# Routed experts: a ring of eight, gathers three turns ahead of the compute, and ahead of the addition on POOL

## The chip, the cores and the metric
The kernel runs on one core of a Trainium2 chip. The metric is the device time of one launch in microseconds (us); smaller is better. Before the change it is 7984.45 us, the median of 3 runs (7981.56 to 7990.22).

A core has a tensor engine (TensorE, PE; its weight loads are listed apart as PEld), a vector engine (VectorE, DVE), a scalar engine (ScalarE, ACT), a general engine (GpSimd, POOL) and a queue that only issues transfers (SyncE, SP). Each runs its own instructions in order, and they meet at semaphores. Transfers run on 16 DMA engines.

## What is computed
The program is two transformer-like layers on 8 x 1024 tokens of 256 values. The change touches one part of the first layer's second half, a mixture of experts:

```python
scores = softmax(xf @ gate_w.T)                      # 64 experts, 8192 tokens
_, idx = top_k(scores + gate_b, 6)
# each expert takes its first 128 chosen tokens
h  = silu(einsum('ecd,eid->eci', xb, w1)) * einsum('ecd,eid->eci', xb, w3)
yb = einsum('eci,edi->ecd', h, w2)                   # inner width 176
y  = zeros_like(xf).at[tok].add(contrib * wf[:, None])
z  = silu(xf @ ws1.T) * (xf @ ws3.T) @ ws2.T         # the shared expert, every token
return y + z
```

Everything is float32. Ahead of it stand attention and the routing; behind it a two-way state-space layer and a second mixture of experts. Those parts are not touched.

## The kernel before
The function `experts` treats the 64 routed experts one per *turn*. Into the same turns it mixes the second half of the shared expert: 8 blocks of 512 tokens, one block in every 8 turns (`PER` = 8). The first half of the shared expert has been done by the stage ahead.

For one routed expert the steps are these, each on its engine:

- SP loads the two weight tiles (`weights`, L1010 and L1011) into a ring of `RING` slots.
- POOL copies the expert's column of token numbers (L1031), waits for that copy, and issues an indirect transfer that gathers 128 rows of 320 values (L1034) into `xg`, a ring of `RING` slots.
- TensorE transposes the rows (`turn`, L1057), VectorE copies the result out (`turned`, L1158).
- TensorE makes the hidden product of 16 matmuls (`hidden`, L1068); ScalarE applies Silu to one half (`gates`, L1121), VectorE multiplies by the other (`hidden`, L1163).
- TensorE makes the output of 4 matmuls (`out`, L1077); VectorE weights it into `yb` (`weighted`, L1171).
- POOL issues an indirect transfer that adds the 128 rows to the result in memory (`add`, L1040). Two experts may share a token, so each addition waits until the one before it has landed.

The shared work of a block sits at fixed turns of its eight. The rows come in at turn 0 (SP's `load`, L1015). Two sets of four transposes stand in turns 1 and 2 (L1086, copied by ScalarE at L1128). Four hidden products stand in turns 3 to 6 (L1097, with ScalarE's L1135 and VectorE's L1178). The shared output stands in turn 7: two halves of 16 matmuls (L1109). Its one bank is emptied by VectorE (L1185) between the halves and after them. SP's `store` (L1019) in turn 7 waits for that, and SP is in order, so the weight loads that follow wait too.

The order on each engine is written out by `staged`: it takes a list of pairs (lag, step), and in turn e it emits each step for expert e - lag, in the order of the list, and then the shared work of that turn. TensorE has hidden of e-1, transposes of e, output of e-2. VectorE has hidden of e-1, copy of e, weighting of e-2. POOL has the addition of e-3 and behind it the gather of e. The first eight turns are written out, then comes a loop over blocks, then the last turns without shared work.

Slots come free like this: the weights of expert e wait until the output of e-4 has been made (`y_full`), and a gather waits until the addition of e-4 has landed (`added`), which on POOL the addition ahead of it has already waited for. All of the waits in question are `alone`: a wait and a no-op on the issuing engine, so that what stands behind it waits as well.

Of the kernel before, what the change touches and what calls it, by code (L numbers as in the profile page):

```python
# [19 lines left out]
ALU = mybir.AluOpType  # L20
# [3 lines left out]
P = 128  # L24
NB, T, D = 8, 1024, 256
# [33 lines left out]
def need(eng, sem, value):  # L59

    if not (isinstance(value, int) and value <= 0):
        eng.wait_ge(sem, value)
# [529 lines left out]
NE, TOPK, CAP = 64, 6, 128  # L592
# [6 lines left out]
NBLK = N // BLK  # L599
EARLY = NBLK // 2  # L600
# [338 lines left out]
def experts(nc, sem, io, x1, y, moe, vals):  # L939


    RING, PER = 4, NE // (NBLK - EARLY)
    with ExitStack() as ctx:
        sb = lambda name, shape, dt=F32: ctx.enter_context(nc.sbuf_tensor("ex_" + name, shape, dt))
        pb = lambda name, shape: ctx.enter_context(nc.psum_tensor("ex_" + name, shape, F32))
# [5 lines left out]
        xg = sb("xg", [P, RING, ROW])  # L951
        xT = sb("xT", [P, 2, DC, P])
        sil, hT = sb("sil", [HC, 2, 2, P]), sb("hT", [HC, 2, 2, P])
        yb = sb("yb", [P, RING, D])
        ws1, ws3, ws2 = sb("ws1", [P, DC, SHID]), sb("ws3", [P, DC, SHID]), sb("ws2", [HC, 4, D])
        xc, xsT, yo = sb("xc", [P, 4, D]), sb("xsT", [P, DC, BLK]), sb("yo", [P, 4, D])
        ssil, shT = sb("ssil", [HC, BLK]), sb("shT", [HC, 4, BLK])
# [7 lines left out]
        idx_ok, added = sem("ex_idx_ok"), sem("ex_added")  # L965
# [9 lines left out]
        def staged(eng, stages, beside):  # L975


            most = max(lag for lag, _ in stages)

            def turn(e, at, s):  # L980
                q, i = at % RING, 2 * s + at // RING
                for lag, stage in stages:
                    if not isinstance(e, int) or 0 <= e - lag < NE:
                        stage(e - lag, (q - lag) % RING, i + (q - lag) // RING)
                if at in beside and (not isinstance(e, int) or e < NE):
                    beside[at](s)

            for e in range(PER):
                turn(e, e, 0)
            with eng.Fori(1, NE // PER) as s:  # L990
                for at in range(PER):
                    turn(PER * s + at, at, s)
            for e in range(NE, NE + most):
                turn(e, e % PER, e // PER)

        with nc.Block() as block:
# [27 lines left out]
            @block.gpsimd  # L1024
            def _(pool):
                alone(pool, tokT_ok, 1)

                def gather(e, q, i):

                    alone(pool, added, 16 * (e - RING + 1))  # L1030
                    nc.gpsimd.tensor_copy(idx[:, q], tokT[:, e:e + 1] if isinstance(e, int) else tokT[:, bass.ds(e, 1)]  # L1031
                                          ).then_inc(idx_ok, 1)
                    alone(pool, idx_ok, e + 1)
                    nc.gpsimd.indirect_dma_start(xg[:, q], None, x1, bass.IndirectOffsetOnAxis(ap=idx[:, q], axis=0)  # L1034
                                                 ).then_inc(gathered[q], 16)

                def add(e, q, i):
                    alone(pool, yb_ok, e + 1)
                    alone(pool, added, 16 * e)
                    nc.gpsimd.indirect_dma_start(moe, bass.IndirectOffsetOnAxis(ap=idx[:, q], axis=0), yb[:, q], None,  # L1040
                                                 compute_op=ALU.add).then_inc(added, 16)

                staged(pool, [(3, add), (0, gather)], {})
                alone(pool, added, 16 * NE)

            @block.tensor
            def _(pe):
                pe.wait_ge(loaded, 16 * 4)
                pe.wait_ge(tok_ok, 1)
                nc.tensor.transpose(ps_i[:, 0:NE], tok[:, :], ident[0:NE, 0:NE]).then_inc(tokT_full, 1)  # L1050
                pe.wait_ge(shared_in, 16 * 3)

                def turn(e, q, i):
                    pe.wait_ge(gathered[q], 16 * i + 16)
                    need(pe, t_out, e)
                    for k in range(DC):
                        last = nc.tensor.transpose(ps_t[:, P * k:P * k + P], xg[:, q, P * k:P * k + P], ident[:, :])  # L1057
                    last.then_inc(t_full, 1)

                def hidden(e, q, i):  # L1060
                    pe.wait_ge(w_in[q], 32 * i + 32)
                    pe.wait_ge(t_out, e + 1)
                    need(pe, h_ok, e)
                    for m in range(2):
                        for c in range(2):
                            for k in range(DC):
                                at = HID * m + HC * c
                                last = nc.tensor.matmul(ps_h[:, P * (2 * m + c):P * (2 * m + c) + P],  # L1068
                                                        w13[:, q, k, at:at + HC], xT[:, q % 2, k, :],
                                                        start=(k == 0), stop=(k == DC - 1))  # L1070
                    last.then_inc(h_full, 1)

                def out(e, q, i):
                    pe.wait_ge(h_ok, e + 1)
                    need(pe, yb_ok, e)
                    for c in range(2):
                        last = nc.tensor.matmul(ps_y[:, 0:D], hT[:, q % 2, c, :], w2[:, q, c, :], start=(c == 0), stop=(c == 1))  # L1077
                    last.then_inc(y_full, 1)

                def shared_turn(k):  # L1080
                    def step(s):
                        if k == 0:
                            pe.wait_ge(x_in, 16 * s + 16)
                        need(pe, st_out, DC * s + k)
                        for t in range(4):
                            last = nc.tensor.transpose(ps_st[:, P * t:P * t + P], xc[:, t, P * k:P * k + P], ident[:, :])  # L1086
                        last.then_inc(st_full, 1)
                    return step

                def shared_hidden(c):  # L1090
                    def step(s):
                        if c == 0:
                            pe.wait_ge(st_out, DC * s + DC)
                        need(pe, sh_ok, 4 * s + c)
                        for m, w in enumerate((ws1, ws3)):
                            for k in range(DC):
                                last = nc.tensor.matmul(ps_sh[:, m, :], w[:, k, HC * c:HC * c + HC], xsT[:, k, :],  # L1097
                                                        start=(k == 0), stop=(k == DC - 1))
                        last.then_inc(sh_full, 1)
                    return step  # L1100

                def shared_out(s):
                    pe.wait_ge(sh_ok, 4 * s + 4)
                    for b in range(2):
                        need(pe, z_ok, 2 * s + b)
                        for t in range(2):
                            tok = P * (2 * b + t)
                            for c in range(4):
                                last = nc.tensor.matmul(ps_sz[:, D * t:D * t + D], shT[:, c, tok:tok + P], ws2[:, c, :],  # L1109
                                                        start=(c == 0), stop=(c == 3))  # L1110
                        last.then_inc(z_full, 1)

                staged(pe, [(1, hidden), (0, turn), (2, out)],
                       {1: shared_turn(0), 2: shared_turn(1), **{3 + c: shared_hidden(c) for c in range(4)}, 7: shared_out})

            @block.scalar
            def _(act):
# [13 lines left out]
                def shared_gate(c):  # L1131
                    def step(s):
# [2 lines left out]
                        nc.scalar.activation(ssil[:, :], ps_sh[:, 0, :], ACT.Silu).then_inc(ssil_ok, 1)  # L1135
                    return step

                staged(act, [(1, gates)],
                       {1: shared_turn(0), 2: shared_turn(1), **{3 + c: shared_gate(c) for c in range(4)}})

            @block.vector
            def _(dve):
# [23 lines left out]

                def weighted(e, q, i):
                    dve.wait_ge(y_full, e + 1)
                    need(dve, added, 16 * (e - RING + 1))
                    weight = xg[:, q, D + e:D + e + 1] if isinstance(e, int) else xg[:, q, bass.ds(D + e, 1)]  # L1170
                    nc.vector.tensor_scalar(yb[:, q], ps_y[:, 0:D], weight, None, ALU.mult).then_inc(yb_ok, 1)  # L1171

                def shared_gate(c):
                    def step(s):
                        dve.wait_ge(ssil_ok, 4 * s + c + 1)
                        if c == 0:
                            need(dve, z_full, 2 * s)
                        nc.vector.tensor_tensor(shT[:, c, :], ssil[:, :], ps_sh[:, 1, :], ALU.mult).then_inc(sh_ok, 1)  # L1178
                    return step
# [5 lines left out]
                        nc.vector.tensor_tensor(yo[:, 2 * b:2 * b + 2, :], ps_sz[:, :].rearrange("p (t n) -> p t n", t=2),  # L1185
                                                xc[:, 2 * b:2 * b + 2, :], ALU.add).then_inc(z_ok, 1)

                staged(dve, [(1, hidden), (0, turned), (2, weighted)], {**{3 + c: shared_gate(c) for c in range(4)}, 7: sums})
DI, NS, DR, TAPS = 2 * D, 16, 16, 4
IC = DI // P  # L1190
CW = 512
# [1199 lines left out]
```

## Time and profile before
| | |
|---|---|
| median of 3 runs | 7984.45 us |
| the profiled execution | 8010.1 us |
| its span | 8008.3 us |
| TensorE busy in the span | 6521.5 us (81%) |
| VectorE | 5126.3 us (64%) |
| POOL | 4264.0 us (53%) |
| ScalarE | 3401.2 us (42%) |
| mean granted clock of TensorE | 0.865 |

The profile is of one execution, and its time is a little above the median of the runs. The busy time of an engine is a sum over all stages, and each stage has its own limit. So the reader should go to the stretch of the changed part and ask there which wait ends last. The granted clock is the share of TensorE's full speed: 1.0 is 2.4 GHz, 0.5 is 1.2 GHz, and a mean between them says how the stretch is divided between these two levels. In the timeline the bracket behind a row says how long the engine stood idle before it and what ended that.

### The profile page before, as it was taken

The page shows a single profiled execution, that of the slowest core. Times are in us where ns is not written, and L with a number is a line of the kernel's source. Part 1 is how long each engine was busy: PE and PEld are TensorE (multiplying, and loading weights), DVE is VectorE, ACT ScalarE, POOL GpSimd, SP SyncE. Part 2 cuts the span into 40 slices and gives each one's busy share as a digit, 9 for nine tenths or more (in the row PEclk, how much of TensorE's full clock was granted, in tenths as well). Part 3 has the DMA queues.
Part 4 walks back from the last instruction along what each step waited for, and adds up shares of the span by engine and source line. Part 5 has one row for each costly group of instructions (what it writes and reads, how often), then busy time and mean ns, then how long its engine had stood idle before and what let it go on. Part 6 is the DMA issues. An engine that isn't in the chain of part 4 may idle for free. (4 is left out here: it accounts for less than half of the span.)

```text
span 8008.3 us, 93210 instructions
## 1 busy us (share of the span) xinstructions
PE 6521.5 (81%) x25353; PEld 3056.9 (38%) x25353; DVE 5126.3 (64%) x6712; ACT 3401.2 (42%) x5974; POOL 4264.0 (53%) x2638
## 2 busy tenths in 40 slices
PE   7899988986877758788887878878788787489997
PEld 3444444434455522222222223223223222356665
DVE  6666666645611129889798897989989899511113
ACT  1344444442000026666565665656656565111111
POOL 4212222200022229888798887978979799133333
PEclk8999999997777778888888888879889888689999
DMA  4223332204143333333343342333334333222224
GB/s 88 56 53 65 65 66 59 58 21 129 37 105 86 99 84 87 86 96 93 73 99 81 98 104 71 89 84 97 97 80 107 77 86 75 90 66 58 48 58 108
DMA packets 416601, 636.80 MB, mean 80 GB/s; under 512 B 62534, under 2 KB 227718, under 8 KB 413766
## 3 DMA queue, kind: packets, MB, share of 16 engines
q1 hardware_dynamic: 377110, 569.68, 28.5%
q0 software_dynamic: 38960, 60.97, 4.1%
q8 instruction: 220, 3.60, 0.2%
q14 instruction: 311, 2.55, 0.1%
HBM read 489.85 MB, written 147.10 MB: 80 GB/s over the span
## 5 line engine op out<-in xcount | busy, mean ns | idle before, releaser
L1550 POOL TENSOR_TENSOR ss_h<-ss_h,ss_C 128x1024 f32<-128x1024 f32 x1024 | 2388.9, 2361 | 380.4 <-DVE ss_h L1733 231.9
L1604 ACT ACTIVATE ss_ps_e<-ss_dtr,ss_A 128x512 f32<-128x512 f32 x2048 | 1391.8, 688 | 1175.5 <-DVE ss_h L1733 1076.9
L1733 DVE TENSOR_TENSOR_SCAN ss_h<-ss_ps_e,ss_hs,ss_h 128x512 f32<-128x512 f32 x1024 | 1235.8, 1263 | 42.1 <-ACT ss_ps_e L1604 42.1
L1733 DVE TENSOR_TENSOR_SCAN ss_h<-ss_ps_e,ss_h 128x512 f32<-128x512 f32 x1024 | 1172.7, 1202 | 18.8 <-ACT ss_ps_e L1604 18.8
L403 ACT ACTIVATE at_pt<-at_psT 128x512 f32<-128x512 f32 (+3 forms) x1536 | 711.8, 490 | 1060.4 <-PE at_psT L575 797.2
L1801 PE MATMUL ss_ps_y<-ss_h,ss_sel 128*32 128x512 f32 x4096 | 1067.5, 670 | 47.1 <-POOL ss_h L1550 47.0
L1718 DVE TENSOR_TENSOR ss_h<-ss_ps_r,ss_B 128x2048 f32<-128x2048 f32 x384 | 872.2, 2271 | 358.6 <-PE ss_ps_r L1787 242.1
L457 DVE TENSOR_REDUCE at_mx<-at_ring 128x1 f32<-128x512 f32 (+3 forms) x1536 | 783.5, 551 | 212.8 <-PE at_ring L548 130.6
L1787 PE MATMUL ss_ps_r<-ss_dtu,ss_rep 128*128 128x512 f32 x768 | 489.2, 723 | 496.4 <-DVE ss_h L1718 310.2
L1558 POOL TENSOR_TENSOR ss_h<-ss_dur,ss_B 128x1024 f32<-128x1024 f32 x256 | 599.1, 2365 | 32.3 <-PE ss_ps_y L1801 19.8
L1801 PEld LDWEIGHTS ss_ps_y<-ss_h,ss_sel 128*32 128x32 f32 x4096 | 237.2, 122 | 905.8 <-issue 727.2
L545 PE MATMUL at_ring<-at_Ks,at_Qs 96*128 96x512 bf16 (+3 forms) x1536 | 517.6, 352 | 61.6 <-DVE at_mx L457 49.8
L572 PE MATMUL at_psT<-at_Qs,at_Ks 99*128 99x512 bf16 (+3 forms) x1536 | 526.7, 346 | 46.5 <-ACT at_pt L403 20.5
L2185 POOL DMA_INDIRECT acc<-ce_yb,ce_idx x128 | 202.5, 1582 | 534.6 <-DVE ce_yb L2264 515.1
L2244 ACT ACTIVATE ce_hT<-ce_ps_h 128x512 f32<-128x512 f32 x256 | 152.9, 597 | 770.0 <-PE ce_ps_h L2220 770.0
L1846 PE MATMUL ss_ps_a<-ss_upad,ss_convd 128*128 128x512 f32 x1024 | 458.2, 595 | 6.1 <-ACT ss_sz L1665 5.7
L2232 PE MATMUL ce_ps_y<-ce_w,ce_hT 128*128 128x256 f32 x2048 | 451.4, 381 | 1.4 <-ACT ce_hT L2244 1.4
L2220 PE MATMUL ce_ps_h<-ce_xT,ce_w 128*128 128x512 f32 x1024 | 446.8, 594 | 0.0
L1787 PEld LDWEIGHTS ss_ps_r<-ss_dtu,ss_rep 128*128 128x128 f32 x768 | 139.6, 210 | 777.8 <-DVE ss_h L1718 423.2
L2232 PEld LDWEIGHTS ce_ps_y<-ce_w,ce_hT 128*128 128x128 f32 x2048 | 387.7, 191 | 56.6 <-ACT ce_hT L2244 3.0
L572 PEld LDWEIGHTS at_psT<-at_Qs,at_Ks 99*128 99x128 bf16 x1536 | 151.3, 99 | 506.9 <-ACT at_pt L403 345.3
L348 POOL TENSOR_SCALAR at_ve<-at_mv 128x8 f32<-128x8 f32 x16 | 3.3, 204 | 639.2 <-DVE at_mv L491 364.7
(240 smaller groups left out, 9425.4 us busy)
## 6 DMA issues: line engine op xcount, KB each, us to landing
ss_dtr<-ss_scr_dt SPq DMA_DIRECT2D x512, 256.0 KB, 4.8
ss_B<-ss_scr SPq DMA_DIRECT2D x128, 256.0 KB, 5.1
ss_scr_dt<-ss_upad SPq DMA_DIRECT2D x128, 256.0 KB, 2.0
ss_dur<-ss_scr_du SPq DMA_DIRECT2D x512, 64.0 KB
ss_C<-ss_scr SPq DMA_DIRECT2D x256, 128.0 KB, 5.9
at_scr<-at_parts SPq DMA_DIRECT2D x32, 768.0 KB, 3.9
at_Qs<-at_scr SPq DMA_DIRECT2D x192, 128.0 KB, 4.7
at_Ks<-at_scr SPq DMA_DIRECT2D x192, 128.0 KB, 7.2
```

Of the source, the lines that this page charges most:

```text
L403: nc.scalar.activation(pt[:, o // 4 % PTB, h, 0:hi - lo], psT[:, o % STB, 0:hi - lo], ACT.Exp, scale=HD ** -0.5).then_inc(exp_done, 1)
L457: nc.vector.tensor_reduce(mx[:, h, qt, ck:ck + 1], R[:, 0:w], AX, ALU.max).then_inc(ring_free, 1)
L545: last = nc.tensor.matmul(R[:, 0:hi - lo], Qs[0:KS, c, h, P * qt:P * qt + P], Ks[0:KS, c, h, lo:hi], start=True, stop=not diagonal)
L572: last = nc.tensor.matmul(psT[:, bank, 0:hi - lo], Ks[0:KM, c, 4 * g + h, P * j:P * j + P], Qs[0:KM, c, 4 * g + h, lo:hi], start=True, sto ...
L1550: nc.gpsimd.tensor_tensor(x, x, C4[:, 2 * half:2 * half + 2], ALU.mult).then_inc(S["g_ok"], 1)
L1558: nc.gpsimd.tensor_tensor(h[:, ring(s, G), 2 * half:2 * half + 2], dur[:, :].unsqueeze(1).broadcast_to([P, 2, CW]), B4[:, s % 2, 2 * half: ...
L1604: nc.scalar.activation(ps_e[:, m % E], dtr[:, k % 2, G % GB], ACT.Exp, scale=A[:, d, G, n:n + 1]).then_inc(S["exp_ok"], 1)
L1718: nc.vector.tensor_tensor(h[:, ring(s, G)], ps_r[:, :].unsqueeze(1).broadcast_to([P, QN, CW]), B4[:, s % 2], ALU.mult).then_inc(S["bu_ok"], 1)
L1733: nc.vector.tensor_tensor_scan(x, ps_e[:, m % E], x, hs[:, G, n:n + 1] if s % CH else 0.0, ALU.mult, ALU.add).then_inc(S["h_ok"], 1)
L1787: nc.tensor.matmul(ps_r[:, :], rep[:, g, :], dtu[:, s % 2, c], start=True, stop=True).then_inc(S["rep_full"], 1)
L1801: last = nc.tensor.matmul(ps_y[rows, :], sel[:, :], h[:, ring(s, g), n], start=False, stop=(n == QN - 1))
L2232: last = nc.tensor.matmul(ps_y[:, half, D * j:D * j + D], hT[:, q % 2, c, tok:tok + P], w2[:, e, c, :], start=(c == 0), stop=(c == FC - 1))
```

## The change
The ring of weights, token numbers and gathered rows gets eight slots instead of four (`RING` = 8), and the ring of weighted results keeps four (`YRING`). In POOL's turn the gather of expert e now stands first, and the addition of e-4 behind it; before, the addition of e-3 stood first. On TensorE, ScalarE and VectorE the steps are shifted by two turns: transposes and copy belong to e-2, hidden and gates to e-3, output and weighting to e-4. So an expert is gathered two turns earlier in relation to its transposes than before, and by its place ahead of the addition some part of a third. The shared work stays in its turns. Two turns more are needed behind the last block on the compute engines, one more on POOL.

```diff
-    RING, PER = 4, NE // (NBLK - EARLY)
+    RING, YRING, PER = 8, 4, NE // (NBLK - EARLY)
...
-        yb = sb("yb", [P, RING, D])
+        yb = sb("yb", [P, YRING, D])
...
             def turn(e, at, s):
-                q, i = at % RING, 2 * s + at // RING
+                q, i = at % RING, PER // RING * s + at // RING
...
-                    nc.gpsimd.indirect_dma_start(moe, bass.IndirectOffsetOnAxis(ap=idx[:, q], axis=0), yb[:, q], None,
+                    nc.gpsimd.indirect_dma_start(moe, bass.IndirectOffsetOnAxis(ap=idx[:, q], axis=0), yb[:, q % YRING], None,
                                                  compute_op=ALU.add).then_inc(added, 16)
 
-                staged(pool, [(3, add), (0, gather)], {})
+                staged(pool, [(0, gather), (4, add)], {})
...
-                staged(pe, [(1, hidden), (0, turn), (2, out)],
+                staged(pe, [(3, hidden), (2, turn), (4, out)],
...
-                staged(act, [(1, gates)],
+                staged(act, [(3, gates)],
...
-                    need(dve, added, 16 * (e - RING + 1))
+                    need(dve, added, 16 * (e - YRING + 1))
...
-                    nc.vector.tensor_scalar(yb[:, q], ps_y[:, 0:D], weight, None, ALU.mult).then_inc(yb_ok, 1)
+                    nc.vector.tensor_scalar(yb[:, q % YRING], ps_y[:, 0:D], weight, None, ALU.mult).then_inc(yb_ok, 1)
...
-                staged(dve, [(1, hidden), (0, turned), (2, weighted)], {**{3 + c: shared_gate(c) for c in range(4)}, 7: sums})
+                staged(dve, [(3, hidden), (2, turned), (4, weighted)], {**{3 + c: shared_gate(c) for c in range(4)}, 7: sums})
```

## Rows read from the trace of the kernel before

**Rows 1.** timeline of TensorE: start us, us busy, instruction, idle before it
```profile
2209.48 0.66 PE L1057 MATMUL ex_ps_t<-ex_ident,ex_xg 128*128 128x128 f32 x2 [8.94 <-DMA ex_xg<-x,ex_idx]
```

**Rows 2.** timeline of all engines, end of the stage
```profile
2857.50 1.03 PE L1077 MATMUL ex_ps_y<-ex_w,ex_hT 88*128 88x256 f32 x4
...
2859.92 1.57 POOL L1040 DMA_INDIRECT moe<-ex_yb,ex_idx  x1 [16.23 <-DVE ex_yb L1171]
...
2864.50 1.55 POOL L1040 DMA_INDIRECT moe<-ex_yb,ex_idx  x1 [3.01 <-DMA moe<-ex_yb,ex_idx]
2872.53 0.10 POOL L1529 MEMSET ss_mhalf<- 128x8 f32 x1 [6.47 <-POOLq L2308]
```

**Rows 3.** waits of TensorE in the stage: us in total, times, longest
```profile
PE ex_ps_t L1057 <- DMA ex_xg<-x,ex_idx: 136.6, 53, 8.9
PE ex_ps_h L1068 <- DMA ex_w<-ew2T: 23.4, 7, 3.9
```

**Rows 4.** groups by line: busy us, mean ns, idle before and its releasers
```profile
L1109 PE MATMUL ex_ps_sz<-ex_ws,ex_shT 88*128 88x256 f32 x256 | 99.3, 571 | 6.3 <-DVE ex_yo L1185 6.3
```

**Rows 5.** busy us (instructions) of PE, PEld, DVE, ACT, POOL, clock, DMA share, GB/s
```profile
2209.40:2855.00 645.60, 487.04 (x1960) 344.84 (x1961) 114.22 (x236) 52.31 (x111) 172.66 (x184) 0.77 0.37 92
1950.00:2190.00 240.00, 219.16 (x576) 121.46 (x576) 165.22 (x109) 28.18 (x49) 0.00 (x0) 0.81 0.19 65
...
2424.20:2439.00 14.80, 14.02 (x33) 10.49 (x32) 1.17 (x2) 0.00 (x0) 2.80 (x3) 0.50 0.11 20
...
2450.00:2475.00 25.00, 15.56 (x60) 12.89 (x61) 3.56 (x8) 1.93 (x4) 5.61 (x6) 0.64 0.33 80
```

**Rows 6.** timeline of all engines, the loop through one gather
```profile
2499.59 0.48 DVE L1171 TENSOR_SCALAR ex_yb<-ex_ps_y,ex_xg 128x256 f32<-128x256 f32 x1 [0.64 <-PE ex_ps_y L1077]
...
2501.01 1.60 POOL L1040 DMA_INDIRECT moe<-ex_yb,ex_idx  x1 [4.88 <-DVE ex_yb L1171]
...
2503.61 1.00 POOL L1034 DMA_INDIRECT ex_xg<-x,ex_idx  x1 [0.79 <-POOL ex_idx L1031]
...
2506.39 0.44 PE L1057 MATMUL ex_ps_t<-ex_ident,ex_xg 128*128 128x128 f32 x2 [1.86 <-DMA ex_xg<-x,ex_idx]
```

**Rows 7.** timeline of TensorE, a turn without a wait
```profile
2479.00 1.91 PE L1068 MATMUL ex_ps_h<-ex_xT,ex_w 128*88 128x128 f32 x16
2480.99 0.44 PE L1057 MATMUL ex_ps_t<-ex_ident,ex_xg 128*128 128x128 f32 x2
2481.27 1.03 PE L1077 MATMUL ex_ps_y<-ex_w,ex_hT 88*128 88x256 f32 x4
2482.14 3.60 PE L1097 MATMUL ex_ps_sh<-ex_xsT,ex_ws 128*88 128x512 f32 x8
2485.57 1.91 PE L1068 MATMUL ex_ps_h<-ex_xT,ex_w 128*88 128x128 f32 x16
```

**Rows 8.** timeline of all engines, start of a block
```profile
2521.59 3.62 PE L1068 MATMUL ex_ps_h<-ex_xT,ex_w 128*88 128x128 f32 x16
...
2525.08 0.37 SPq L1015 DMA_DIRECT2D ex_xc<-x  x1
...
2530.70 1.00 POOL L1034 DMA_INDIRECT ex_xg<-x,ex_idx  x1 [0.79 <-POOL ex_idx L1031]
...
2536.18 0.69 PE L1057 MATMUL ex_ps_t<-ex_ident,ex_xg 128*128 128x128 f32 x2 [4.09 <-DMA ex_xg<-x,ex_idx]
```

**Rows 9.** line of the addition, its transfers
```profile
DMA to landing us min/median/max: 3.6/3.8/8.0
```

**Rows 10.** tile of the shared rows, its transfers
```profile
DMA to landing us min/median/max: 4.9/5.3/10.1
```

**Rows 11.** timeline of TensorE, a shared output at the fast level
```profile
2590.94 0.44 PE L1057 MATMUL ex_ps_t<-ex_ident,ex_xg 128*128 128x128 f32 x2 [2.06 <-DMA ex_xg<-x,ex_idx]
...
2592.08 3.62 PE L1109 MATMUL ex_ps_sz<-ex_ws,ex_shT 88*128 88x256 f32 x16
...
2600.04 1.91 PE L1068 MATMUL ex_ps_h<-ex_xT,ex_w 128*88 128x128 f32 x16
```

## The prediction

> **What bounds the kernel now.** I read the page's totals first, then TensorE's waits in the stage, then the busy time by stretch, then the timeline of single turns. TensorE is the busiest engine of the program, but that average over stages says little: the change touches only the routed experts, which run from their first transposes at 2209.5 us [rows 1] to 2872.5, where the next stage's first memset starts [rows 2]. There TensorE works in order, and the reader is to see two kinds of loss. The first is waiting: 136.6 us for gathered rows (53 waits, all on the transposes, the first of 8.9), 23.4 for weights in 7 waits [rows 3], 6.3 for VectorE between the halves of the shared output [rows 4]. The second is the clock: from 2209.4 to 2855.0 TensorE is busy 487.0 of 645.6 us at a mean granted clock of 0.77 [rows 5], so the work is 487.0 x 0.77 = 375 us at 2.4 GHz, 46.9 for each of the 8 blocks of eight turns; 112 us go to the 1.2 GHz level.
>
> The wait is a loop, shown by one turn [rows 6]: VectorE's weighting starts at 2499.59, the addition is issued at 2501.01, the gather behind it on POOL at 2503.61, and TensorE's transposes start at 2506.39. So a gather is ready 6.8 us after the weighting of the expert three before it, and TensorE has one shared and one hidden product to put beside that. A turn in which it didn't wait takes 6.57 us (2479.00 to 2485.57) at the fast level: hidden 1.99, transposes and output 1.15, shared hidden 3.43 [rows 7].
>
> **The change part by part.**
> *The gather leaves the loop.* POOL issues gather e+1 directly behind addition e-4, which follows TensorE's output of turn e; its transposes stand in turn e+3, behind two whole turns and a hidden product. The tightest place is the start of a block, where turns have no shared product. Let t = 0 be the end of the shared output. With fast turns (turn 0: 3.14; turns 1 and 2 with four shared transposes more, 0.6 at twice the two of [rows 7]) the transposes of turn 3 stand at 3.1 + 3.7 + 3.7 + 2.0 = 12.5. Turn 0's output starts at 2.3; output to addition took 2.42 (2857.50 to 2859.92) [rows 2], addition to gather 2.6 [rows 6], so the gather is issued at 7.3. One in this same place, beside the burst of weights, needed 5.5 us (2530.70 to 2536.18) [rows 8]: there at 12.8, 0.3 late. With the longest landing of an addition, 8.0 [rows 9], the next gather is later too, but turns 3 and 4 by then have 3.43 us of shared products each. So the gather waits fall from 127.7 (136.6 less the first) to between 0 and 3 us a block. The first 8.9 stays.
>
> *Weights eight deep.* The load of expert e now waits for the output of e-8. SP still stops in turn 7 at the store of the shared result, and the next block's weights stand behind it. They were used one turn later; now hidden product 8s+8 stands in turn 8s+11, over 10 us after, so the 23.4 us go. There is a cost beside them. The load of the shared rows stands behind the store and one expert's weights; it was issued at 2525.08 with a median landing of 5.3 [rows 8, 10], at 2530.4, and that is 8.8 us after the hidden product behind the shared output began (2521.59) [rows 8]. In a block of fast turns its transposes stand at 3.1 + 3.1 = 6.3. I book 2.5 us a block; the ends are 0 (a half-speed turn 0 hides it) and 3. Where it waits, it covers the late gather of turn 3, so one of the two is booked.
>
> *POOL's order.* What stands behind an addition that waits (for VectorE, or for the addition before it) is the next gather, and TensorE waits for that three turns later. POOL's own turn, addition to the end of the gather, is 3.6 us (2501.01 to 2504.61) [rows 6]. Two additions with nothing between them are 4.58 apart (2859.92 to 2864.50), the second held by the landing of the first [rows 2]. The 3.6 fit into these 4.58, so the chain of additions needs 8 x 4.58 = 37 us a block, less than TensorE, which hides it, though by less than before.
>
> *Shifted turns.* After 2209.5 the first block has five hidden products, five pairs of transposes and output, one set of shared transposes and all other shared work; what it leaves stands at the end, in four turns without shared work. There the additions are late: output 60 starts 2.3 us after the last shared output, addition 60 at 4.7, addition 63 at 4.7 + 3 x 4.58 = 18.4, and from the last addition to the next stage is 8.0 (2864.50 to 2872.53) [rows 2]. Addition 63 stood 9.5 behind the last shared output (2855.0, the end of the long stretch in [rows 5]), so the tail grows by 9.
>
> *The clock.* The turns from 2450 to 2475, with TensorE busy 15.6 of 25 us, had a mean of 0.64 [rows 5]; the turn without a wait has the spacing of the fast level. The shared output differs: one stood at 0.50 throughout with TensorE busy 14.0 of 14.8 us (2424.2 to 2439.0) [rows 5]; another, behind a wait of 2.06 us, stayed fast and took 2592.08 to 2600.04, 7.96 us [rows 11]. All eight together are busy 99.3 us [rows 4], which is two of the fast kind and six of the slow. Without waits I expect most to be entered fast and to stay so. A block at the fast level is 8 x 3.14 + 4 x 3.43 + 2 x 0.6 + 7.96 = 48.0 us, and 0.3 for turn 0, where no shared work covers VectorE's copy of the transposes: 48.3. The nearest dense work of another kind is the shared stage before (1950 to 2190), busy 219.2 of 240 us at 0.81 [rows 5]; that gives the other end, 46.9 / 0.81 = 57.9, with 1.2 of VectorE's waits 59.1. I take 2.0 us a block of slow-level loss, near the fast end, because the rows of these same turns are nearer than another stage's.
> The Trainium skill (TensorE: Matmul & The Clock Gate, section HAM oscillation) says that waits between bursts of matmuls throw the clock back, and that a fed array stays warm. The six shared outputs that were fed and slow don't agree with it; by that rule alone the 2.0 would be 0 and the time 14 us lower.
>
> **The sum**, on the profiled execution (span 8008.3, time 8010.1): a block is 48.3 + 2.5 + 2.0 = 52.8. From 2209.5: first block 13.7 + 8.0 + 0.6 + 5 x 1.99 + 5 x 1.15 = 38.0, and 2 for the slow level in which it starts; seven blocks 369.6; tail 18.4 + 8.0 = 26.4. The stage ends at 2645.5 instead of 2872.5: 227 us less, and all behind it moves unchanged. The profiled time lies 25.7 us above the median of the runs, 7984.45; the saving is taken from the median: 7757. With 48.3 a block it is 7726, with 59.1 + 2.5 = 61.6 it is 7819.
>
> **Rivals.**
> *A, the shared outputs stay slow.* Each costs 14.8 instead of 7.96, and a slow turn behind it some 2: a block of 59.6, saving 179: 7805. For it: six of eight did, and the 0.81 of the shared stage. Against: each was entered behind a wait that goes.
> *B, the additions become the bound.* They are serial; if each landed in 8.0 us instead of 3.8 [rows 9], the period is 4.58 + 4.2 = 8.8, and 64 of them take 562 us from about 2222: end 2792, saving 80: 7904. It decides from a period of 52.8 / 8 = 6.6, a landing of 5.8. For it: five sets of weights instead of three are free to go in the first turn of a block. Against: the DMA share is only 0.37 in the stage [rows 5]. The Trainium skill (DMA: Bandwidth & Descriptors, section Issuing engines are not separate DMA queues) speaks for it: whatever engine starts them, transfers share the same 16 DMA engines and interleave.
> *C, slower: the clock stays at 1.2 GHz through the stage.* A block takes 2 x 46.9 + 1.2 = 95, the end is 2209.5 + 76 + 665 + 30 = 2980: 108 us more, 8092. It decides where the mean clock falls below 0.57 (blocks of 85). For it only the slow shared output; against it every turn like [rows 7].
> *D, it doesn't do what it says:* POOL holds each gather behind a late addition, and the gather waits stay. Then 23.4 go and 9 come: 7970.
>
> **How the numbers follow.** Forecast (blocks of 48 to 56 us, 7726 to 7780) 0.55; A (to 7830) 0.30; B 0.07; C 0.03; D 0.05. The range 7715 to 7835 holds the first two and leaves the rest out. Faster or slower counts from 0.2%, 16 us, about what a measurement of this kernel can tell: faster is the forecast, A, B and half of D; slower is C; the same is the rest of D.
>
> **What would show it.** Gather waits on the transposes under 40 us and weight waits near none; about 2 us on the shared transposes once a block; shared outputs of 8 us, not 15; a mean clock of 0.9 or more (A: about 0.8); additions at least 4.6 us apart and landing under 5.8 (B: above); the last addition some 18 us after the last shared output. The prediction is wrong if the stage takes over 510 us from its first transposes, or if TensorE waits long for something not named here.

## The result and the profile after

The changed kernel takes 7766.46 us (median of 4 runs, 7730.65 to 7780.78), the kernel before, timed beside it, 7987.24: a ratio of 0.9742, 95% interval 0.9704 to 0.9779. That is 221 us less; 227 were forecast. In two later comparisons the same pair stood at 0.9724 and 0.9707 (229 and 240 us less).

The measure used from here on is the *stretch*: from the stage's first transposes to its last addition, in the profiled execution. It was 655.0 us (2209.5 to 2864.5 [rows 1, 2]) and is 414.5 now; the forecast made it 428.0 (2645.5 less the 8.0 behind the last addition, less 2209.5).

TensorE's waits in the stage (us in total, times, longest), to be held against [rows 3]; in a window from the first transposes on, which leaves out the first wait of the stage (7.3 us, now for the shared rows):

```profile
PE ex_ps_st L1086 <- DMA ex_xc<-x: 17.9, 7, 3.7
PE ex_ps_t L1057 <- DMA ex_xg<-x,ex_idx: 6.4, 6, 2.5
PE ex_ps_sz L1109 <- DVE ex_yo L1185: 6.3, 8, 0.8
PE ex_ps_h L1068 <- DVE ex_xT L1158: 2.8, 9, 0.3
```

The 127.7 us for gathered rows (136.6 less the first wait of 8.9) have become 6.4, the weights are gone from the list, and a wait for the shared rows has come, once in each of the seven full blocks. Then the long window that answers to the first of [rows 5], and the shared output that answers to [rows 4]:

```profile
2181.80:2586.30 404.50, 370.98 (x1966) 274.07 (x1967) 110.51 (x237) 52.19 (x111) 169.63 (x181) 0.97 0.60 147
```
```profile
L1109 PE MATMUL ex_ps_sz<-ex_ws,ex_shT 88*128 88x256 f32 x256 | 58.7, 382 | 6.3 <-DVE ex_yo L1185 6.3
```

TensorE now works 371 of 404.5 us at a granted clock of 0.97; before it was 487 of 645.6 at 0.77. All eight shared outputs are of the fast kind (58.7 us busy instead of 99.3). So of the 241 us by which this window is shorter some 116 are slow work that is gone (487.0 less 371.0, TensorE's busy time for the same products), and the rest was waiting.

The start of a block, timeline of all engines (start, duration, instruction, idle time before it and its releaser). The last shared output ends at 2270.30:

```profile
2271.42 0.40 SPq L1019 DMA_DIRECT2D y<-ex_yo  x1
2272.42 0.38 SPq L1010 DMA_DIRECT2D ex_w<-ew  x1
2272.99 0.44 SPq L1011 DMA_DIRECT2D ex_w<-ew2T  x1
...
2273.76 0.38 SPq L1015 DMA_DIRECT2D ex_xc<-x  x1
2274.46 0.37 SPq L1010 DMA_DIRECT2D ex_w<-ew  x1
...
2274.98 1.60 POOL L1040 DMA_INDIRECT moe<-ex_yb,ex_idx  x1 [5.89 <-DVE ex_yb L1171]
...
2280.37 0.65 PE L1086 MATMUL ex_ps_st<-ex_ident,ex_xc 128*128 128x128 f32 x4 [3.67 <-DMA ex_xc<-x]
...
2280.86 3.57 PE L1068 MATMUL ex_ps_h<-ex_xT,ex_w 128*88 128x128 f32 x16
...
2283.86 1.60 POOL L1040 DMA_INDIRECT moe<-ex_yb,ex_idx  x1 [5.29 <-DMA moe<-ex_yb,ex_idx]
...
2292.18 1.60 POOL L1040 DMA_INDIRECT moe<-ex_yb,ex_idx  x1 [4.73 <-DMA moe<-ex_yb,ex_idx]
...
2297.53 1.60 POOL L1040 DMA_INDIRECT moe<-ex_yb,ex_idx  x1 [1.76 <-DMA moe<-ex_yb,ex_idx]
```

The reader is to see three things. The shared rows are issued at 2273.76, behind the store and one expert's weights, and TensorE waits for them until 2280.37. Behind that wait the hidden product takes 3.57 us instead of 1.91: the granted clock from 2281 to 2284 is 0.50. And the additions, issued in one queue with the gathers, stand 8.9 and 8.3 us apart here, each held by the landing of the one before. POOL's waits say the same for the stage; in the trace of before 414.1 us were waited for VectorE and 3.0 for landings:

```profile
POOL moe L1040 <- DMA moe<-ex_yb,ex_idx: 102.8, 47, 5.5
POOL moe L1040 <- DVE ex_yb L1171: 79.1, 15, 10.3
```

### The profile page after: what moved, and what is told of

Read it like the earlier page. It is cut to its first block and busy times, and to the rows that moved or that the text cites. A ratio compares the mean times of both kernels' runs of the same rounds, so it can differ in the third digit from the quotient of the medians.

```text
span 7751.1 us, 93223 instructions
## 1 busy us (share of the span) xinstructions
PE 6372.8 (82%) x25353; PEld 2972.0 (38%) x25353; DVE 5125.9 (66%) x6712; ACT 3399.9 (44%) x5974; POOL 4260.1 (55%) x2638
```

## The experiments

Each stands with its stretch; total times decide only where they are named. The reason is a second movement, in the stage ahead, which no kernel here touches: its output products L857 are busy 57.4 us in two of the three profiles of the changed kernel and 91.8 in the third (more on it at the end). The changed kernel's stretch in these three is 414.5, 413.4 and 413.4.

**The changed kernel again**, beside other versions.

> The changed kernel again, to stand beside the next ones on the same chip. First transposes to last addition 410 to 420 us (414.5 in its first profile), gather waits under 15 us, waits for the shared rows about 25 us, time 7740 to 7790.

Measured: 7754.40 us, ratio 0.9724 (0.9688 to 0.9761), stretch 413.4.

**The lead of the gather, undone.** In the changed kernel POOL's order goes back to the one before, a lead of three turns:

```
-                staged(pool, [(0, gather), (4, add)], {})
+                staged(pool, [(3, add), (0, gather)], {})
```

> The changed kernel with POOL's order put back: addition of e-3 first, gather of e behind it; eight buffers and shifted turns stay. Theory (the lead of the gather does it): a gather again follows the addition of the expert three before it, so the loop is the old one. Gather waits on the transposes come back to 110 to 140 us in the stage, weight waits stay near 0, the mean clock in the stage falls to about 0.78 and most shared outputs take 15 us. First transposes to last addition 620 to 645 us (655.0 before, 414.5 after), time 7950 to 7980. Rival (eight buffers and the shift do it, the order on POOL is detail): gather waits under 20 us, the stretch at most 430 us, time about 7770.

Stretch 644.9, time 8023.29 against 8000.88 beside it, ratio 1.0024 (0.9991 to 1.0057). TensorE's waits:

```profile
PE ex_ps_t L1057 <- DMA ex_xg<-x,ex_idx: 161.7, 51, 9.0
PE ex_ps_st L1086 <- DMA ex_xc<-x: 8.1, 1, 8.1
PE ex_ps_sz L1109 <- DVE ex_yo L1185: 6.3, 8, 0.8
```

Eight buffers, the shift and the early weights are all still in, the weights' wait is still gone, and the gain is gone: what was waited for weights is now waited for gathers (161.7, where 127.7 + 23.4 = 151.1 stood without the first wait [rows 3]). The gathers' waits came out above what I expected, the time too; the stretch is 10 us shorter than in the kernel before, the time is not. The gather's lead is nearly the whole change. The deeper ring is what makes room for it: a gather waits for the addition that frees its slot, and with four slots that addition would stand behind it on POOL. How many slots fewer than eight would do, no run shows.

**One turn more, not two.** The order of the changed kernel, but the addition one turn earlier, so that a gather is ordered behind an addition four turns before it instead of five:

```
-                staged(pool, [(0, gather), (4, add)], {})
+                staged(pool, [(0, gather), (3, add)], {})
```

> The changed kernel with the addition of e-3 instead of e-4 behind the gather of e, so that gather e+1 follows the addition of e-3: a lead one expert shorter, all else as changed. Theory: in turns with shared products two turns still cover the gather; in the first turns of a block they don't. Turn 0's gather lands 12.8 us into a block, its transposes stand at 8.8 plus the wait for the shared rows of about 2.5. So 2 to 5 us of gather wait a block and some slow clock behind it: the stretch from first transposes to last addition 430 to 455 us, time 7780 to 7810. Rival 1 (the fifth expert of lead is not needed): 414 us, 7766. Rival 2 (every turn needs it): over 1 us of wait in every turn and a mean clock under 0.85, the stretch over 500 us, time over 7850.

Stretch 466.2, longer than I expected; 7818.37 us, ratio 0.9801 (0.9743 to 0.9859). There are 37.8 us of gather waits in 14 places, and the clock is 0.93. The first extra turn brings 179 us (644.9 to 466.2), the second 52.

**The shift, undone.** The compute steps go back to the turns they had before, on all three engines:

```
-                staged(pe, [(3, hidden), (2, turn), (4, out)],
+                staged(pe, [(1, hidden), (0, turn), (2, out)],
...
-                staged(act, [(3, gates)],
+                staged(act, [(1, gates)],
...
-                staged(dve, [(3, hidden), (2, turned), (4, weighted)], {**{3 + c: shared_gate(c) for c in range(4)}, 7: sums})
+                staged(dve, [(1, hidden), (0, turned), (2, weighted)], {**{3 + c: shared_gate(c) for c in range(4)}, 7: sums})
```

> The changed kernel with the compute steps put back by two turns on TensorE, ScalarE and VectorE (hidden of e-1, transposes of e, output of e-2); POOL's order and the eight buffers stay. Theory: on TensorE the order of hidden, transposes and output among themselves is the same with or without the shift, so the gather's lead is too. The shift only moves them against the shared work and against the store on SP. Weight waits come back (7 of about 3.5 us, 25 us), the waits for shared rows go (25.3 us in the changed kernel) since the weights' wait covers them, and the tail is about 9 us shorter. Gather waits under 20 us; the stretch 400 to 420 us; time 7750 to 7775. Rival (the shift is what puts turns between gather and use): gather waits over 100 us, the stretch over 600 us, time about 7960.

Stretch 413.8; 7775.46 us, ratio 0.9747 (0.9691 to 0.9804).

```profile
PE ex_ps_h L1068 <- DMA ex_w<-ew2T: 29.8, 7, 4.6
PE ex_ps_t L1057 <- DMA ex_xg<-x,ex_idx: 8.7, 2, 8.4
PE ex_ps_sz L1109 <- DVE ex_yo L1185: 6.3, 8, 0.8
```

No wait for the shared rows, but one for weights at the same place, once a block. The shift doesn't give the gathers their lead: that comes from POOL's order against the outputs, and both kernels have it. So the two turns that "The change" counts by the shift were not the gain. The shift gives the weights two turns and moves two turns' work behind the last block, and here these come out even.

**Is the clock a matter of the feeding alone?** The kernel before, with products that nobody reads put in front of each turn's transposes: eight of 128 x 256, then four. They take time, and no wait's cause is removed; only the array is fed where it stood.

```
+                pe.wait_ge(tokT_ok, 1)
...
+                    for _ in range(8):
+                        nc.tensor.matmul(ps_i[:, 0:D], ident[:, :], ws1[:, 0, 0:D], start=True, stop=True)
```

> The kernel before with 8 extra matmuls (128x256, into a bank that is free by then) on TensorE ahead of each turn's wait for the gather: added work of 64 x 8, at least 110 us at the fast level, whose product nobody reads. All waits and buffers stay as before. Theory (the second half of the gain is the clock, which the waits throw back): the extra matmuls lie in the waits, the mean clock rises from 0.77 to over 0.9, shared outputs take 8 us instead of 15, and a turn is then set by the loop through the gather, about 8.3 us: a block some 73 us instead of 82.7. The stretch about 575 us (560 to 610), time 7890 to 7940, faster with more work. Rival (the clock falls for another reason, or it costs nothing since the loop sets the end): the stretch 655 us or up to 110 us more, time 7987 to 8095.

```profile
L1056 PE MATMUL ex_ps_i<-ex_ws,ex_ident 128*128 128x256 f32 x1024 | 234.7, 383 | 4.3 <-DMA ex_ws<-ws2T 4.3
L1112 PE MATMUL ex_ps_sz<-ex_ws,ex_shT 88*128 88x256 f32 x256 | 58.7, 382 | 6.3 <-DVE ex_yo L1188 6.3
```

Clock 0.99 and all shared outputs fast, as expected. But the stretch is 633.1, above the range, and the time unchanged (0.9993, 0.9964 to 1.0021): eight products are 3.44 us a turn at the fast level, and that is more than the mean wait they filled (127.7 us in 52 places, 2.5 us). So the half portion:

> The kernel before with 4 extra matmuls ahead of each turn's wait for the gather instead of 8, since 8 took 3.44 us a turn at the fast level and so more than most waits. 4 take 1.72. Theory (clock): the mean clock stays above 0.9 and the extra work lies wholly in waits; a turn is set by the loop through the gather, 8.3 to 8.6 us, and turn 7 by its own work, 12.8: a block of about 72, the stretch 560 to 590 us, time 7900 to 7940, faster than before though TensorE does more and no wait was removed. Rival (the clock is worth nothing where a loop sets the pace): the stretch 630 to 660 us, no change.

```profile
L1056 PE MATMUL ex_ps_i<-ex_ws,ex_ident 128*128 128x256 f32 x512 | 125.7, 390 | 4.4 <-DMA ex_ws<-ws2T 4.4
L1112 PE MATMUL ex_ps_sz<-ex_ws,ex_shT 88*128 88x256 f32 x256 | 58.7, 382 | 6.3 <-DVE ex_yo L1188 6.3
```

Stretch 597.4, a little above the range; ratio 0.9959 (0.9942 to 0.9977); clock 0.95. With 126 us of work added and no wait's cause removed, the stage is 58 us shorter. So the slow work of the kernel before was a consequence of its waits and not of its shared outputs, and rival A, which kept the shared outputs slow whatever the waits, has no ground left.

**The new wait for the shared rows.** First by order: SP loads them ahead of the block's first weights.

```
+                    if q == 0:
+                        load(i)
...
-                staged(sp, [(0, weights)], {0: load, PER - 1: store})
+                staged(sp, [(0, weights)], {PER - 1: store})
```

> The changed kernel with SP's load of the shared rows issued in front of the weights of the same turn instead of behind them; both still stand behind the store. Theory (the wait for shared rows is SP's order: store, weights, load): the load is issued about 1.2 us earlier and has no weights ahead of it, so the 18 us of these waits after the first block fall to under 6, and some of the slow hidden products behind them go too. The stretch 395 to 408 us, time 7745 to 7760. Rival (the wait hides late gathers of turn 3, which take its place): the shared rows come in time but gather waits rise by as much, the stretch 412 to 418 us, no change.

Stretch 413.1; 7776.38 us, ratio 0.9744 (0.9727 to 0.9761). The wait for shared rows falls to 7.2 us in all, 5.8 of it the first; the gathers' is 26.1 us in 15 places, against 4.5 in the changed kernel of the same comparison. The wait only changed its place, as the rival had it. Then by time: the store, for which SP stops, goes to the fourth turn of the next block, so that the loads of the block's start no longer stand behind it (`store_before` is the store of the block before).

```
-                staged(sp, [(0, weights)], {0: load, PER - 1: store})
+                staged(sp, [(0, weights)], {0: load, 3: store_before})
+                store(NBLK - EARLY - 1)
```

> The changed kernel with SP's store of a shared block moved from its turn 7 to turn 3 of the next block, so that the weights of turn 0 and the load of the shared rows don't stand behind it. Theory (SP's order): the load goes out as soon as the block's sums are made, with nothing ahead of it; waits for the shared rows after the first block near 0, weight waits 0. The stretch 388 to 402 us, time 7735 to 7755. Rival (gathers of turn 3 come late in place): gather waits of 15 to 25 us, the stretch 410 us or more.

Stretch 405.3, outside what I expected (388 to 402); 7761.65 us, ratio 0.9713 (0.9685 to 0.974), and so no different in time from the 7754.40 beside it. Only the first wait for shared rows is left (9.1), but 21.7 us go to gathers, 14 times:

```profile
PE ex_ps_t L1062 <- DMA ex_xg<-x,ex_idx: 21.7, 14, 2.3
```

So when the shared rows come in time, the gathers are late in their place, as the rival had it; they stand behind the additions on POOL. The next two runs give the gathers one turn more.

**The changed kernel a third time**, beside them:

> The changed kernel once more beside the last two: stretch from first transposes to last addition 410 to 418 us (414.5 and 413.4 so far), time 7735 to 7785.

Measured: 7753.40 us, ratio 0.9707 (0.9673 to 0.974), stretch 413.4.

**Store later and one more turn of lead:** the edit above, and

```
-                staged(pool, [(0, gather), (4, add)], {})
+                staged(pool, [(0, gather), (5, add)], {})
```

> The kernel with the later store, and the addition of e-5 instead of e-4 behind the gather of e, so that gather e+1 follows the addition of e-5: a lead one expert longer. Theory (in e6 what is left is the lead at the start of a block: gathers of turns 3 and 4 stand behind additions that come late there): gather waits fall from 21.7 us to under 5, nothing else changes; the stretch 382 to 392 us (405.3 there), time 7715 to 7755. Rival (the serial additions set the pace in those turns, so a longer lead only moves the wait): gather waits stay over 15 us or VectorE's weighting waits for additions and TensorE's output with it, the stretch 400 to 408 us.

Stretch 376.8, shorter than expected; 7727.85 us (7689.55 to 7745.38), ratio 0.9664 (0.963 to 0.9698). Waits of TensorE, the window, and the ends of three blocks by their second shared output:

```profile
PE ex_ps_st L1091 <- DMA ex_xc<-x: 8.4, 1, 8.4
PE ex_ps_sz L1114 <- DVE ex_yo L1190: 6.3, 8, 0.8
PE ex_ps_h L1073 <- DVE ex_xT L1163: 2.8, 9, 0.3
```
```profile
2204.90:2571.70 366.80, 357.47 (x1972) 265.70 (x1972) 110.04 (x237) 52.32 (x111) 169.66 (x180) 1.00 0.64 162
```
```profile
2239.01 3.72 PE L1114 MATMUL ex_ps_sz<-ex_ws,ex_shT 88*128 88x256 f32 x16 [0.78 <-DVE ex_yo L1190]
2284.88 3.72 PE L1114 MATMUL ex_ps_sz<-ex_ws,ex_shT 88*128 88x256 f32 x16 [0.78 <-DVE ex_yo L1190]
2330.74 3.72 PE L1114 MATMUL ex_ps_sz<-ex_ws,ex_shT 88*128 88x256 f32 x16 [0.78 <-DVE ex_yo L1190]
```

No gather is waited for, the clock is 1.00, and a block takes 45.9 us. It is the best of the versions run: 25.6 us below the changed kernel beside it in the medians, 36.6 in the stretch (the intervals of the two ratios overlap a little, so the stretch carries it). POOL shows what comes next, by the first six of one block's eight additions:

```profile
2287.13 1.60 POOL L1045 DMA_INDIRECT moe<-ex_yb,ex_idx  x1 [0.88 <-DMA moe<-ex_yb,ex_idx]
2293.11 1.60 POOL L1045 DMA_INDIRECT moe<-ex_yb,ex_idx  x1 [2.40 <-DVE ex_yb L1176]
2301.13 1.60 POOL L1045 DMA_INDIRECT moe<-ex_yb,ex_idx  x1 [4.42 <-DMA moe<-ex_yb,ex_idx]
2308.98 1.60 POOL L1045 DMA_INDIRECT moe<-ex_yb,ex_idx  x1 [4.26 <-DMA moe<-ex_yb,ex_idx]
2313.57 1.60 POOL L1045 DMA_INDIRECT moe<-ex_yb,ex_idx  x1 [1.00 <-DMA moe<-ex_yb,ex_idx]
2318.17 1.60 POOL L1045 DMA_INDIRECT moe<-ex_yb,ex_idx  x1 [1.01 <-DMA moe<-ex_yb,ex_idx]
```

Only one of the eight waited for VectorE, 2.4 us in a block of 45.9; the others waited for the landing of the one before. TensorE's own work and the serial additions are now about equally long.

**The same, unshifted:** both edits above and the compute steps of the kernel before.

> The same with the compute steps put back by two turns, as in e3. Theory: the shift is needed only for weights that stand behind SP's store; the store is moved, so without the shift there are no weight waits (at most 1 us a block, since the second weights of a block follow the load of the shared rows by one turn), and the tail is about 9 us shorter: the stretch 375 to 388 us, time 7705 to 7750. Rival (the weights behind the load come late without the shift): weight waits of 15 us or more, the stretch 390 us or more.

Stretch 384.6; 7742.78 us, ratio 0.9691 (0.9662 to 0.972). 8.1 us are waited for weights, 7 times. By the stretch the shift is worth 8 us here; the medians (15 us apart, with intervals that overlap) don't tell more.

## Why the prediction came out as it did

Its terms, against the changed kernel's rows:

| term, us | forecast | measured |
|---|---|---|
| first block | 40.0 | 37.4 |
| a block at the fast level | 48.3 | 45.9 (from the run without waits) |
| wait for the shared rows, a block | 2.5 | 2.6 (17.9 / 7) |
| late gathers and slow work, a block | 0 + 2.0 | 0.9 + 2.0 |
| a block in all | 52.8 | 51.4 |
| last shared output to last addition | 18.4 | 17.5 |
| from there to the next stage | 8.0 | 8.8 |

The measured blocks are the spacing of the second shared outputs, (2575.23 - 2215.74) / 7; the 2.0 is what 51.4 leaves over 45.9, 2.6 and 0.9. By the rows, 1.7 of it is slow work (below).

**The gather leaves the loop: right in kind, the place wrong.** The waits fell from 127.7 (without the first) to 6.4. I put the tightest place at turn 3 and let turn 4 go because it has shared work. It is turn 4, behind two long landings in a row:

```profile
2326.32 1.60 POOL L1040 DMA_INDIRECT moe<-ex_yb,ex_idx  x1 [6.80 <-DVE ex_yb L1171]
...
2335.18 1.60 POOL L1040 DMA_INDIRECT moe<-ex_yb,ex_idx  x1 [5.27 <-DMA moe<-ex_yb,ex_idx]
...
2337.78 1.00 POOL L1034 DMA_INDIRECT ex_xg<-x,ex_idx  x1 [0.79 <-DVE ex_yb L1171]
```
```profile
2344.23 0.44 PE L1057 MATMUL ex_ps_t<-ex_ident,ex_xg 128*128 128x128 f32 x2 [2.02 <-DMA ex_xg<-x,ex_idx]
...
2345.37 5.29 PE L1097 MATMUL ex_ps_sh<-ex_xsT,ex_ws 128*88 128x512 f32 x8
```

The timeline of POOL, then of TensorE: the gather is held to 2337.78 by the second addition, and lands 6.5 us later. Of the seven waits for shared rows, the five that were followed by slow work were followed by at most 0.8 us of gather wait in their block; the two that the clock survived (2330.27 and 2433.05) were followed by 2.02 and 2.46. In these two the slow work came all the same, behind the late gather: the shared hidden product at 2345.37 takes 5.29 instead of 3.60, with a granted clock of 0.52 in its first 3 us. So each of the seven blocks has about 1.7 us of slow work behind one of its waits, and the two with the late gather are the longest, 52.2 and 52.7 us against 50.5 to 51.4. I had booked one of the two waits, and both came: 2.6 and 0.9 a block.

**The weights: right.** No wait for them is left, and the shared rows behind the store cost 2.6 where 2.5 stood.

**POOL's order: mis-sized.** I gave the chain of additions 8 x 4.58 = 37 us a block, from the one pair at the quiet end of the stage [rows 2]. Out of the burst they are 4.6 apart, but the first three spacings of a block are 8.9, 8.3 and 5.4; by an estimate from these rows a block's chain is about 45.6 (8.9 + 8.3 + 5.4 + 5 x 4.6). It lay hidden here. In the kernel with the longer lead it has no more room. Rival B asked for additions 6.6 apart on average; the chain of 45.6 makes it 5.7, with a landing of 8.3 at the most, so B didn't come about, but its mechanism works at every start of a block. In that place the 16 DMA engines are full (two windows at the start of the block; the columns are those of [rows 5], the DMA share the last but one):

```profile
2271.00:2279.00 8.00, 5.36 (x40) 4.45 (x38) 2.63 (x7) 0.76 (x2) 2.80 (x3) 1.00 0.82 244
2279.00:2285.00 6.00, 4.63 (x25) 4.59 (x26) 0.12 (x1) 0.96 (x2) 1.14 (x2) 0.72 1.06 297
```

From 2302 to 2322, where the additions are 4.6 apart, the share is 0.35. The stage's mean share of the kernel before, 0.37, which I held against B, says nothing of a burst. The Trainium skill (DMA: Bandwidth & Descriptors, section Issuing engines are not separate DMA queues) says that transfers share the same 16 DMA engines whichever engine starts them. The trace agrees: beside the loads that SP starts, the additions that POOL starts stand 8.9 and 8.3 apart instead of 4.6.

**The clock: near in size, and the fast block mis-sized.** The rows show 1.7 us of slow work a block where 2.0 stood, and no shared output was slow. The 2.0 was a choice near one end of 0 to 10.8 (59.1 less 48.3) and not a sum of rows, so that it came this near is in part luck. What was wrong is the turn from which I built the block: I called [rows 7] a turn without a wait. From its hidden product to its transposes are 1.99 us, and the transposes take 0.44. In the changed kernel they are 1.75 and 0.38:

```profile
2285.79 1.91 PE L1068 MATMUL ex_ps_h<-ex_xT,ex_w 128*88 128x128 f32 x16
2287.54 0.38 PE L1057 MATMUL ex_ps_t<-ex_ident,ex_xg 128*128 128x128 f32 x2
2287.75 1.03 PE L1077 MATMUL ex_ps_y<-ex_w,ex_hT 88*128 88x256 f32 x4
2288.62 3.60 PE L1097 MATMUL ex_ps_sh<-ex_xsT,ex_ws 128*88 128x512 f32 x8
```

In [rows 7] a gather was just late: the transposes started 0.08 us after the hidden product ended instead of in its shadow, with no bracket in the row; their 0.44 is that of the transposes behind a shown wait [rows 6]. The row of their weight loads, in the kernel before, has the bracket:

```profile
2480.99 0.20 PEld L1057 LDWEIGHTS ex_ps_t<-ex_ident,ex_xg 128*128 128x128 f32 x2 [0.30 <-DMA ex_xg<-x,ex_idx]
```

A turn is 2.83 us and not 3.14, and 8 x 0.31 = 2.5 accounts for the 2.4 by which 48.3 was too long. This error hid the late gathers that I had left out: 2.4 too much against 0.9 too little. Seven blocks that are 1.4 us shorter each, the first block's 2.6 and the tail's 0.9 are together the 13.5 us by which the stretch beat the forecast.

By the rule of the Trainium skill (TensorE: Matmul & The Clock Gate, section HAM oscillation) that a fed array keeps its clock, the 2.0 was to be 0. The runs with fed waits (0.95 and 0.99) and the one without waits (1.00) agree with it; in the changed kernel the waits that remain keep the 1.7 alive. The slow shared outputs of the kernel before I read as a case against the rule; none was slow once the waits ahead of them were gone or filled. But why one stayed at 0.50 while it was busy 14.0 of 14.8 us [rows 5] stays open. The wait ahead of it, in the kernel before, was as long as the 2.06 us ahead of the fast one [rows 11]:

```profile
2422.48 0.44 PE L1057 MATMUL ex_ps_t<-ex_ident,ex_xg 128*128 128x128 f32 x2 [2.06 <-DMA ex_xg<-x,ex_idx]
```

**The total.** The stretch fell by 240.5 and the medians by 221, 229 and 240, against 227 forecast. The forecast took everything outside the stage as unmoved. In the profiled pair it wasn't: 27.7 us less ahead of the first transposes, 11.0 more behind the last addition (5143.8 to 5154.8), which is why the spans differ by 257. That is of the size of the error in the stretch, so the nearness of the total is in part luck and no proof of the terms.

**Rivals C and D** found nothing: the clock rose, and the waits went.

## What to carry to other kernels

Where a queue works in order and holds both a load and a step that waits for the compute, count the turns from the step that the load is queued behind to the load's use: here one line of order was worth 179 us for its first turn, 52 for the second. Waits on TensorE cost twice, by their length and by the slow work behind them, and so a new buffer or an earlier load counts only if no other wait in the same place takes over. Before a turn is taken as free of waits, compare the durations of its instructions with other rows of the same form and look at the weight loads too: a short wait can have no bracket in the row of the matmuls, as in [rows 7].

## What the runs showed of the hardware

- Behind a wait of 2 to 4 us on TensorE the next hidden product took 3.2 to 3.6 us instead of 1.91 in five of seven blocks (the granted clock was 0.50 from 2281 to 2284, within one of them), and 1.91 in two, behind waits of 2.23 and 2.31 us. What decides between these, the runs don't tell: waits of 2.25, 2.20 and 1.97 us were among the five.
- An untouched stage has two levels too. The output products L857 ahead of the routed experts were busy 57.4 us in two profiles of the changed kernel, 91.8 in the third, and 57 to 98 in the others. These are the first and third of the changed kernel:

```profile
L857 PE MATMUL sh_ps_z<-sh_w,sh_hT 88*128 88x256 f32 x256 | 57.4, 382 | 13.1 <-DVE sh_hT L916 13.1
```
```profile
L857 PE MATMUL sh_ps_z<-sh_w,sh_hT 88*128 88x256 f32 x256 | 91.8, 544 | 16.8 <-DVE sh_hT L916 16.8
```

  The same instructions, 382 or 544 ns: some 34 us on the whole program, for which no run here shows the cause. In the profiled pair these products are busy 91.9 us before and 57.4 after, which is more than the 27.7 us by which the changed kernel's stage begins earlier, and more than several of the experiments moved.
- An addition that lands in 3.8 us in the median took up to 8.3 us in the changed kernel (8.6 in its second profile); the long ones shown stand where the DMA share is 0.8 to 1.06.
